# Cross preparation at one pair a step, and all foldings of values in the self-attention steps, in two layers of a four-layer attention kernel

### What is the reference?

```python
def _block(x, context, ...):
    x = _attn(_layernorm(x, ln1_g, ln1_b), _layernorm(x, ln1_g, ln1_b), a1_wq, a1_wk, a1_wv, a1_wo, a1_bo) + x
    x = _attn(_layernorm(x, ln2_g, ln2_b), context, a2_wq, a2_wk, a2_wv, a2_wo, a2_bo) + x
    h = _layernorm(x, ln3_g, ln3_b) @ ff_w1 + ff_b1
    u, gate = jnp.split(h, 2, axis=-1)
    return u * jax.nn.gelu(gate, approximate=False) @ ff_w2 + ff_b2 + x
```

### What does the change do?

In both layers `KV` and `G` stand one pair to a step in steps 5 to 12. The foldings of the first batch item move to steps 12 and 13 and those of the second from cross steps 2 and 3 to steps 14 and 15. The application of the second norm and its transpose (`LZ`, `LNT`) move from step 14 to step 13. No operation is added or taken away.

```diff
+            if 5 <= s < 5 + PAIRS:
+                beside = {"gap0": [("KV", layer, s - 5)], "gap2": [("G", layer, s - 5)]}
             if s == PAIRS + 1:
-                beside = {"gap0": [("XA", layer, 0)], "gap2": [("LS", layer, 2, 0)]}
-            if 10 <= s < 14:
-                p = 2 * s - 20
-                beside = {"gap0": [("KV", layer, p)], "gap1": [("G", layer, p), ("KV", layer, p + 1)],
-                          "gap2": [("G", layer, p + 1)]}
+                beside["gap0"].insert(0, ("XA", layer, 0))
+                beside["gap2"].append(("LS", layer, 2, 0))
             if s == PAIRS + 2:
                 beside["start"] = [("LR", layer, 2, 0)]
-            if s == 14:
-                beside = {"gap0": [("LZ", layer, 2, 0)], "gap1": [("U", layer, 0, 0)], "gap2": [("LNT", layer, 2, 0)]}
-            if s == 15:
-                beside = {"gap1": [("U", layer, 0, 1)]}
+            if s == 12:
+                beside["gap1"] = [("U", layer, 0, 0)]
+            if s == 13:
+                beside = {"gap0": [("LZ", layer, 2, 0)], "gap1": [("U", layer, 0, 1)], "gap2": [("LNT", layer, 2, 0)]}
+            if s > 13:
+                beside = {"gap1": [("U", layer, 1, s - 14)]}
             self_step(layer, s, beside)
         for k in range(UNITS + 4):
...
             if k == 2:
-                put("U", layer, 1, 0)
                 put("DEN", layer, STEPS - 1)
                 put("ON", layer, STEPS - 1)
-            if k == 3:
-                put("U", layer, 1, 1)
```

### What did one profiled run look like?

The page is one execution under the profiler, slowest core; times in us unless marked ns, Lnnn a source line. Parts: engine busy times, 40 slices in busy tenths (PEclk is TensorE's granted clock), DMA queues, the critical chain, the costliest instruction groups (busy, mean ns, idle before and its releaser), DMA issues.

```text
span 1059.4 us, 13854 instructions
## 1 busy us (share of the span) xinstructions
PE 913.3 (86%) x5276; PEld 550.7 (52%) x5276; DVE 665.9 (63%) x1204; ACT 463.3 (44%) x629; POOL 371.4 (35%) x264
## 2 busy tenths in 40 slices
PE   5998987678758999999999887689999999998876
PEld 2555643344434455554454686454555544556854
DVE  6777765664772766667565596446666665556953
ACT  5554453444523444444544343134444445443431
POOL 2242210000010565555344442005665544544420
PEclk9999998899987999999999998889999999999989
DMA  6000001003002000000000050000000000000000
GB/s 214 15 17 20 14 7 34 1 8 115 0 1 70 1 1 1 1 1 1 1 1 1 1 149 1 1 1 1 1 1 2 1 1 1 1 2 1 1 1 20
DMA packets 14301, 18.73 MB, mean 18 GB/s; under 512 B 1851, under 2 KB 11164, under 8 KB 14108
## 3 DMA queue, kind: packets, MB, share of 16 engines
q1 hardware_dynamic: 14236, 17.85, 5.6%
HBM read 14.58 MB, written 0.52 MB: 14 GB/s over the span
## 4 chain that ended last, share of the span: by engine, by line
PE 65%; DVE 24%; ACT 5%; issue 5%; POOL 1%; DVEq 0%; POOLq 0%
PE st L1018 11%; PE oacc L1034 11%; PE work L975 5%; PE work L992 4%; DVE mneg L1724 3%; PE work L982 3%; PE work L1296 3%; PE oacc L1055 3%; PE oacc L1273 3%; DVE mneg L1669 2%; DVE peak L1603 2%; PE work L1306 2%; PE work L1086 2%; PE oacc L1285 2%; PE work L1139 2%
## 5 line engine op out<-in xcount | busy, mean ns | idle before, releaser
L1724 DVE TENSOR_REDUCE mneg<-work 128x2 f32<-128x1024 f32 x128 | 156.0, 1222 | 99.1 <-PE work L992 98.9
L1400 ACT ACTIVATE probs<-st 128x1024 f32<-128x1024 f32 x128 | 131.1, 1024 | 104.3 <-PE st L1018 104.2
L899 POOL TENSOR_TENSOR psum<-psum,probs 128x1024 f32<-128x1024 f32 x64 | 151.1, 2360 | 67.5 <-ACT probs L1400 64.2
L899 POOL TENSOR_TENSOR psum<-probs 128x1024 f32<-128x1024 f32 x32 | 76.0, 2376 | 201.6 <-ACT probs L1400 201.6
L1034 PE MATMUL oacc<-probs,v 128*64 128x512 f32 x512 | 139.7, 624 | 0.0
L910 POOL TENSOR_TENSOR x_res<-x_res,rows 128x512 f32<-128x512 f32 x20 | 25.8, 1288 | 191.6 <-DVE z L1565 185.3
L1720 DVE TENSOR_TENSOR lo<-work,hi 128x1024 fp32r<-128x1024 f32 x32 | 39.2, 1225 | 72.1 <-ACT hi L1469 71.9
L992 PE MATMUL work<-hi 64*128 64x512 f32 x256 | 65.0, 503 | 6.4 <-DVE lo L1720 4.7
L1669 DVE TENSOR_REDUCE mneg<-work 128x8 f32<-128x616 f32 (+4 forms) x55 | 50.9, 943 | 30.9 <-PE work L1209 20.2
L975 PE MATMUL work<-hT,wa 128*128 128x512 f32 x128 | 63.6, 619 | 1.2 <-DVE rden L1594 0.9
L1018 PE MATMUL st<-hi 64*128 64x512 f32 x256 | 58.9, 454 | 4.0 <-ACT probs L1400 3.7
(11 more groups left out here) (226 smaller groups left out, 1899.9 us busy)
## 6 DMA issues: line engine op xcount, KB each, us to landing
kp<-k SPq DMA_DIRECT2D x32, 64.0 KB, 2.0
wa<-wts_in SPq DMA_DIRECT2D x2, 832.0 KB, 6.4
wb<-wts_in SPq DMA_DIRECT2D x1, 1344.0 KB, 11.6
rows<-rows_in SPq DMA_DIRECT2D x1, 896.0 KB, 6.7
w_l3m<-wts_in SPq DMA_DIRECT2D x1, 768.0 KB, 4.4
w_l2m<-wts_in SPq DMA_DIRECT2D x1, 768.0 KB, 4.2
ks<-k SPq DMA_DIRECT2D x32, 19.5 KB, 1.8
x_res<-x_in SPq DMA_DIRECT2D x2, 256.0 KB, 4.0
```

The costliest lines, as they stand in the source:

```text
L899: pool.tensor_tensor(total, one, probs2[:, u], ALU.add).then_inc(pair_added, 1)
L1400: act.activation(probs2[:, u], st[:, :, :], ACT.Exp, scale=HB ** -0.5).then_inc(st2_taken, 1)
L1724: dve.tensor_reduce(mneg[:, u, 0:HB + 1:HB], w[:, :, :], AX.X, ALU.max, negate=True).then_inc(work_free[it.slot], 1)
```

### What were the times without the change?

| | |
|---|---|
| time, median of 3 runs | 1063.6 us (1060.16 to 1063.86) |
| the profiled execution | 1061.07 us, span 1059.4 us |
| TensorE (PE) busy | 913.3 us, 86% of the span |
| VectorE (DVE) busy | 665.9 us, 63% |
| ScalarE (ACT) busy | 463.3 us, 44% |
| GpSimd (POOL) busy | 371.4 us, 35% |
| chain of work that ended last | PE 65%, DVE 24%, ACT 5%, issue 5%, POOL 1% |

### What happened to the run time?

New time over old: 0.9968, so close to no change.

| | before | after |
|---|---|---|
| median, 12 runs each | 1063.73 us (1060.16 to 1064.92) | 1059.45 us (1056.53 to 1063.48) |
| ratio | | 0.9968, 95% interval 0.9955 to 0.9982 |
| the profiled execution | 1061.07 us, span 1059.4 us | 1063.48 us, span 1061.8 us |
| mean granted TensorE clock in it | 0.950 | 0.937 |

The account below looks back on a forecast made before the run. TensorE was taken to pace the self-attention steps and VectorE the cross steps; 2.8 - 4.1 + 3.2 + 0.4 + 0.5 = 2.8 us per layer, 5.6 for two, makes 1063.6 about 1058 us, 8 times in 10 between 1053 and 1062.5.

Parts of the forecast that it names:

- The outcome that it held likeliest: Whole kernel: faster by over 0.5%, chance 0.53, against 0.40 for within 0.5% and 0.07 for slower.
- Spreading the pairs: Self-attention steps: with one pair a step, eight pairs cost 13.6 instead of 16.4 us, a gain of 2.8 per layer.
- Less crowding around steps 9 and 10: Self-attention steps 9 and 10: less crowding of VectorE may give 0.5 us per layer, an estimate.
- Foldings in the saturated steps: Second batch item's two foldings, moved into saturated self-attention steps, cost 2.05 us each: a loss of 4.1 per layer.
- VectorE's idle time in the cross steps: Cross steps: VectorE's idle stretches of 1.59 and 1.60 us behind two foldings should vanish, a gain of 3.2 per layer.
- The norm's move: Step 14: without the second norm's transpose, the 1.65 us wait ahead of the last turn shortens by about 0.4.

### Why the prediction held, and which of its terms were mis-sized

The prediction added five terms up to a gain of 5.6 us, about 1058 us. Measured were 3.4 us (1.9 to 4.8; 4.3 between medians), 1059.45 us. The direction and the range (1053 to 1062.5) held, and the loss of the foldings was seen; the sizes of several terms were not. The outcome that it held likeliest, faster by over 0.5%, did not come: the gain is 0.32%, within 0.5%, which it had given 0.40.

The main cause of the measured gain is the spreading of the cross preparation to one pair a step. With this alone the kernel took 1056.58 us, ratio 0.9933; with the whole change but without the spreading (and with two of the foldings exchanged) 1062.78 us, ratio 1.0002. In both layers the spreading alone shortened steps 5 to 14 by 2.0 and 2.2 us, all at the full granted clock. The foldings' move takes part of the gain away: with the whole change but the foldings where they were, 1056.49 us, ratio 0.9897 (0.9842 to 0.9952; four runs, one of them 8 us below the others), against 0.9968 (0.9955 to 0.9982) with them moved.

- Spreading the pairs, forecast 2.8 us a layer: right in kind, too large. The wait of 1.06 us for the reduction ahead of the second projection is gone, but every folding of queries (not only every second one) now stands where it waits 0.35 us for ScalarE's copy of the values. A pair alone costs 1.81 us (16.13 less 14.32), not 1.7; four times 4.10 less eight times 1.81 is 1.9 us.
- Less crowding around steps 9 and 10, forecast 0.5: the steps 9 and 10 exceeded their neighbours by 0.66 and 0.62 us before and by 0.50 and 0.75 after in the third layer, 0.65 and 0.65 before and 0.23 and 0.82 after in the fourth. That is a gain of 0.03 and 0.25 us. With the spreading alone, steps 5 to 14 took 2.0 and 2.2 us less than before, where both terms together had promised 3.3.
- Foldings in the saturated steps, forecast 4.1: they cost 4.5 us a layer (166.30 against 161.77 us with and without), since a folding takes 2.2 us of step time in steps 12 and 13 (18.32 us for 16.13 in step 12), not its 2.05 us of products.
- VectorE's idle time in the cross steps, forecast 3.2: the stretch got 2.3 and 2.6 us shorter. The two idle pieces of 1.59 and 1.60 us shrank to 0 and 0.17, but VectorE waited 0.74 us anew, for an output projection. TensorE stands still there for 3.5 us before and after, and its granted clock is 0.50 behind that. Before, the first folding ran at that clock (3.61 us instead of 2.05); now all twelve score products do (0.46 us each instead of 0.30), and the output projection comes behind them. The prediction's sum had no place for the clock of the engine that the work was taken from. The 3.2 us are not far off on average: over both layers of the kernel before, the changed one and six variants, the cross steps took 48.2 to 51.0 us with the foldings in them (mean of eight 49.5) and 45.8 to 47.4 us without (46.6), a gain of 2.9.
- The norm's move, forecast 0.4: the wait ahead of the last turn fell by 0.29 us, from 1.65 to 1.36. By itself the move shows no gain: moving only the norm took 1064.97 us, ratio 1.0009 (0.9989 to 1.0028), and undoing only this in the changed kernel left it at 1059.06 us.
- Not foreseen: step 15 kept the full clock after the change, 13.64 us for 15.22, 1.6 us a layer. That is 3.1 of the 4.2 us by which the two profiled executions differ in these stretches, and no safe gain: with the norm alone moved, step 15 gained the same and the cross steps gave it all back. In these two executions the other terms nearly cancel; that the spreading is the main cause is shown by the times with it alone and without it.

By stretches (steps 5 to 14 of self-attention; step 15, up to the first cross score; the cross steps) the forecast for steps 5 to 14 was +0.4 us a layer and they grew by 1.9; step 15 was forecast unchanged and fell by 1.6. Two errors of about the same size met with opposite signs; that the total came nearer than its terms is luck.

The Trainium skill (Perfetto Trace Analysis, on the optimization strategy) says that where the busiest engine changes between regimes, interleaving them can help. The first half agrees with this trace (TensorE fills its 14.33 us step, VectorE is busy 42.3 of 49.2 us of the cross steps, TensorE 41.2), but here the interleaving that moves TensorE work from the second regime into the first cost 4.5 us a layer and gave back 2.3 and 2.6.

What stays open: why the spreading alone wins 7.1 us where its steps account for 4.2. In its profiled execution step 15 and the cross steps give another 2.7 us, at higher clocks with equal work, and one execution can't tell what of it is systematic. With only the foldings moved the kernel took 1062.82 us, ratio 0.9993 (0.9974 to 1.0012), and so shows no loss. Its one profile has some 3 us of loss in the stretches beside that of before; but where the pairs stand two to a step, the cross steps took 49.2 to 51.0 us with the foldings in them and 45.8 to 47.4 without (four stretches each), 3.5 us less on average, nearly the 3.6 us a layer that the foldings add to steps 5 to 14.

### What carries over to other kernels?

Ask of each job moved which engine sets the pace where it leaves and where it arrives: TensorE work moved from steps that VectorE paces into saturated ones cost 1.8 to 2.2 us of step time for each folding here, and won back about as much at best. A gap that holds two jobs of the same ring of buffers can make the second wait for the reader of the job two places ahead (1.06 us here); one job to a gap avoided that, but look at what the job is then next to (0.35 us of another wait here). When several moves are made at once, time them singly: here one part alone won 7.1 us (4.7 to 9.7), the whole 3.4 (1.9 to 4.8).

### What did the runs show of the hardware?

TensorE's clock in step 15, whose own work was the same in all kernels, fell to half (1.2 GHz) at its start or stayed full (2.4 GHz). A stretch at half clock in it, third layer, before:

```profile
576.00:579.00 3.00, 3.00 (x12) 1.16 (x8) 2.04 (x2) 0.31 (x1) 0.77 (x1) 0.50 0.02 5
```

Behind a wait of 1.64 to 1.66 us ahead of the last turn it fell in four of eight stretches (both layers before, one layer each with the pairs alone and the foldings alone), and the stretch took 15.2 us at a mean of 0.89; behind a wait of 1.36 or 1.37 us it fell in none of eight, 13.6 us. In both cases TensorE had been granted the full clock for the whole of steps 5 to 14. These are sixteen stretches; that the length of the wait decides is not shown, and with a wait of 1.66 us the clock stayed full in both layers where only the second norm was put back.

The stage behind the cross steps, with identical work (from the first product of the gated layer to the first turn of the fourth layer), took 53.29 us before:

```profile
650.71:704.00 53.29, 42.46 (x180) 28.44 (x180) 23.02 (x66) 11.22 (x15) 4.50 (x4) 0.81 0.00 0
```

With the pairs alone spread:

```profile
649.69:699.25 49.56, 38.42 (x179) 25.34 (x180) 23.03 (x66) 11.23 (x15) 4.52 (x4) 0.90 0.00 0
```

and in the whole change with two pairs to a step:

```profile
651.22:706.26 55.04, 44.01 (x180) 29.75 (x180) 23.04 (x66) 11.32 (x15) 4.51 (x4) 0.79 0.00 0
```

5.5 us between two executions of the same stage, with VectorE, ScalarE and GpSimd equally busy and TensorE at a clock of 0.90 or 0.79: more than the whole change is worth. The Trainium skill (TensorE: Matmul & The Clock Gate, part 1) says of the start of a kernel that the number of products at the slow clock differs from run to run. These rows show a spread of the same kind in the middle of a kernel, between kernels that do the same work in that stage; and the twelve runs of the changed kernel went from 1056.53 us at a mean clock of 0.949 to 1063.48 us at 0.937.
